# Scoring a core's own nodes on TensorE instead of by dot products on VectorE, in a graph-attention kernel

**Profile.** One profiled execution on the slowest core, in us unless ns is written; L12 is line 12 of the kernel. 1 busy time (PEld: TensorE's weight loads), 2 busy tenths in 40 slices (PEclk: granted clock), 3 DMA queues, 4 the chain that ended last, 5 costly groups with the idle time before them and its releaser, 6 DMA issues.

```text
span 199.2 us, 4693 instructions; the slowest of 8 cores (198.3 to 199.2 us)
## 1 busy us (share of the span) xinstructions
PE 193.1 (97%) x1710; PEld 171.9 (86%) x1710; DVE 166.5 (84%) x488; ACT 159.5 (80%) x366; POOL 23.7 (12%) x23
## 2 busy tenths in 40 slices
PE   8998999999999999999999999999999999999991
PEld 8997888888888888888888888888888888888871
DVE  0599989999999999999999999999999966015564
ACT  2788789898999999999999999999999800036653
POOL 1031922030300200030003000300210000000000
PEclk9999999999999999999999999999999999999998
DMA  5999999999999988986997689777550000000112
GB/s 123 213 355 328 401 298 327 314 337 329 306 280 296 336 283 270 294 303 235 308 314 263 253 290 313 266 271 247 211 211 5 0 0 3 0 0 30 53 53 79
DMA packets 7941, 43.80 MB, mean 220 GB/s; under 512 B 880, under 2 KB 1904, under 8 KB 3184
## 3 DMA queue, kind: packets, MB, share of 16 engines
q1 hardware_dynamic: 7776, 43.26, 66.3%
q10 hardware_dynamic: 144, 0.26, 0.5%
HBM read 42.47 MB, written 1.05 MB: 218 GB/s over the span
## 4 chain that ended last, share of the span: by engine, by line
PE 85%; DVE 7%; DMA 3%; issue 1%; ACT 1%; SPq 1%; DVEq 0%; ACTq 0%
PE acc L1069 28%; PE acc L1073 27%; PE acc L1071 27%; DMA x_own<-x_own_pairs 3%; DVE dot_out L718 3%; DVE arena L778 1%; PE acc L1102 1%; DVE arena L766 1%; DVE out_rows_sb L921 1%; SPq L388 1%; PE acc L1111 1%; PE acc L1114 1%; PE acc L1118 1%; DVE stats L678 0%; DVE x_plus L915 0%
## 5 line engine op out<-in xcount | busy, mean ns | idle before, releaser
L1069 PE MATMUL acc<-arena 128*128 128x257 f16 x512 | 139.1, 273 | 1.0 <-DVE arena L778 1.0
L1073 PE MATMUL acc<-arena 128*128 128x257 f16 x512 | 139.0, 273 | 0.0
L1071 PE MATMUL acc<-arena 128*128 128x257 f16 x512 | 137.5, 273 | 0.0
L778 DVE SCALAR_TENSOR_TENSOR arena<-r_bc,u_word,arena 128x1024 f32<-128x1024 f32 (+1 forms) x65 | 82.1, 1263 | 3.2 <-PE acc L1073 2.9
L475 ACT ACTIVATE arena<-arena 128x1024 bf16<-128x1024 int32 x64 | 66.4, 1042 | 0.0
L1069 PEld LDWEIGHTS acc<-arena 128*128 128x128 f16 x512 | 50.1, 98 | 7.9 <-DVE arena L778 1.8
L1073 PEld LDWEIGHTS acc<-arena 128*128 128x128 f16 x512 | 50.1, 98 | 6.2
L1071 PEld LDWEIGHTS acc<-arena 128*128 128x128 f16 x512 | 50.1, 98 | 6.2
L526 ACT ACTIVATE arena<-arena,value_scale 128x256 f16<-128x256 f32 x64 | 30.0, 495 | 2.9 <-DVE value_scale L747 2.8
L766 DVE SCALAR_TENSOR_TENSOR arena<-arena,value_scale 128x256 f16<-128x256 f32 x64 | 30.1, 481 | 0.7 <-ACT arena L526 0.7
L452 POOL TENSOR_TENSOR rstd<-var_eps,neg_half 128x8 f32<-128x8 f32 (+1 forms) x9 | 15.6, 1738 | 113.8 <-DVE var_eps L707 109.9
(11 more groups left out here) (73 smaller groups left out, 103.0 us busy)
## 6 DMA issues: line engine op xcount, KB each, us to landing
arena<-adj_columns SPq DMA_DIRECT2D x31, 1024.0 KB, 7.8
arena<-x_nodes SPq DMA_DIRECT2D x6, 1024.0 KB, 10.3
x_own<-x_own_pairs SPq DMA_DIRECT2D x4, 256.0 KB, 5.9
arena<-adj_columns SPq DMA_DIRECT2D x2, 512.0 KB, 9.3
arena<-x_nodes SPq DMA_DIRECT2D x2, 512.0 KB, 12.9
out_rows<-out_rows_sb SPq DMA_DIRECT2D x8, 128.0 KB, 1.7
score_sb<-w_columns_attn ACTq DMA_DIRECT2D x1, 258.0 KB, 5.6
w_sb<-w_rows SPq DMA_DIRECT2D x1, 256.0 KB, 8.0
```

The lines of the kernel that those rows point to most:

```text
L778: nc.vector.scalar_tensor_tensor(out=word[:, j % WORD_RING, rows], in0=r_bc[:, rows], scalar=u_word[:, j:j + 1], in1=mask[:, j % MASK_RING ...
L1069: nc.tensor.matmul(sums, high, value_high, start=(j == 0), stop=False)
L1071: last = nc.tensor.matmul(sums, high, value_rest, start=False, stop=False)
L1073: last = nc.tensor.matmul(sums, rest, value_high, start=False, stop=(j == TILES - 1))
```

**Starting point.**

- median of 3 runs: 201.34 us (201.31 to 201.42)
- profiled execution, span: 199.2 us, the slowest core (cores 198.3 to 199.2)
- PE busy: 193.1 us, 97%
- DVE busy: 166.5 us, 84%
- ACT busy: 159.5 us, 80%
- POOL busy: 23.7 us, 12%
- granted TensorE clock, mean of each core: 0.995 to 1.000
- the chain that ended last, by engine: PE 85%, DVE 7%, DMA 3%
- products of ones (L1033): 92 records, 13.7 us busy

**Task.**

```python
# x (8192, 256) f32, adj (8192, 8192) int32, W (256, 256), attn (512, 1)
f = jnp.maximum(_layernorm(x), 0.0)
h = f @ W
s1 = h @ attn[:256, 0]
s2 = h @ attn[256:, 0]
e = jax.nn.leaky_relu(s1[:, None] + s2[None, :], negative_slope=0.2)
e = jnp.where(adj > 0, e, -9e15)
out = x + jax.nn.elu(jax.nn.softmax(e, axis=1) @ h)
```

**Change tried.** TensorE now makes `wa` as a column (both halves, 128 features at a time). Each pair of own tiles is transposed on TensorE as soon as it is centred, copied to SBUF (the first two pairs by ScalarE, the last two by VectorE), and multiplied with the column, which gives s1 and s2 of a tile together. VectorE centres own tiles 6 and 7. The own group is one part of eight tiles, with one `pack`. The filling products are 13, 4+1+2+0+2, 4 and 3 instead of 15, 26 and 5. The first three tiles, not two, have their high parts added ahead of the rest. The order of ScalarE's masks, values and means in the opening differs slightly. The transfers keep their order. The later groups and the end of the kernel are computed as before.

```diff
-WARM_FIRST, WARM_SECOND, WARM_THIRD = 15, 26, 5
+TWO_PHASE = 3
+WARM_FIRST, WARM_OWN, WARM_ROWS, WARM_LAST = 13, (4, 1, 2, 0, 2), 4, 3
+PAIRS_BY_ACT = 2
+CENTRED_BY_ACT = 6
...
-        PARTS = ((0, 4), (4, 8), (8, 12), (12, 16)) + ...
+        PARTS = ((0, 8), (8, 12), (12, 16)) + ...
# ScalarE
-            for k in range(GROUP):
+            keep_wa_col()
+            for k in range(CENTRED_BY_ACT):
                 centre(0, k)
+            for i in range(PAIRS_BY_ACT):
+                keep_own_T(i)
             keep_wa()
             make_mask(0)
...
-            make_mask(1)
             exps(0)
             keep_r(0)
             value_high(0, 0)
             keep_r(1)
+            make_mask(1)
             value_high(0, 1)
+            make_mask(2)
             value_high(0, 2)
+            make_mask(3)
             mean_by_act(1, 0)
-            make_mask(2)
+            mean_by_act(1, 1)
             value_high(0, 3)
-            mean_by_act(1, 1)
-            make_mask(3)
             mean_by_act(1, 2)
-            exps(1)
             mean_by_act(1, 3)
# VectorE
+            def centre_own(k):
+                dve.wait_ge(mean_ready, FIRST_STEPS)
+                nc.vector.tensor_scalar(centred[:, 0, k, :], x_tile(k), neg_mean[:, k:k + 1], 0.0, ALU.add, ALU.max) \
+                    .then_inc(last_centred, 1)
+
+            def keep_own_T(i):
+                dve.wait_ge(own_T_done, i + 1)
+                nc.vector.tensor_copy(own_T[:, 2 * i:2 * i + 2, :, :], ps_own_T[i][:, :]).then_inc(dve_T_ready, 1)
...
                 measure(0, first)
                 measure(0, first + 1)
-                if i > 0:
-                    means(first - 2, first, i - 1)
-            means(GROUP - 2, GROUP, FIRST_STEPS - 1)
+                means(first, first + 2, i)
             for i in range(NORM_STEPS):
                 norm_step(0, i)
-            for k in range(GROUP):
-                dot_s1(k)
-            dve.wait_ge(s1_dotted, GROUP)
+            for k in range(CENTRED_BY_ACT, GROUP):
+                centre_own(k)
+            for i in range(PAIRS_BY_ACT, OWN_PAIRS):
+                keep_own_T(i)
+            dve.wait_ge(own_scored, 1)
             dve.wait_ge(rstd_ready, 1)
-            nc.vector.tensor_tensor(s1_own[:, :], raw_s1[:, :], rstd[:, 0:OWN], ALU.mult).then_inc(s1_ready, 1)
-            dve.wait_ge(wa_ready, 1)
-            dot_s2(0, 0)
+            nc.vector.tensor_tensor(s1_own[:, :], ps_own[:, :, 0], rstd[:, 0:OWN], ALU.mult).then_inc(s1_ready, 1)
+            nc.vector.tensor_tensor(s2_all[:, 0:GROUP], ps_own[:, :, 1], rstd[:, 0:GROUP], ALU.mult) \
+                .then_inc(s2_ready, 1)
...
-            for k in range(1, PARTS[0][1]):
-                dot_s2(0, k)
-            finish_s2(0)
-            for i in OWN_DOTTED_BEFORE:
-                dot_s2(0, i)
             pack(0)
...
                     if g == 0:
-                        if k == SCORED_AT:
-                            for i in OWN_DOTTED_AT:
-                                dot_s2(0, i)
-                            finish_s2(1)
-                        if k == PACK_AT:
-                            pack(1)
# TensorE
+            def transpose_own(i):
+                if i < OWN_PAIRS - 1:
+                    pe.wait_ge(centred_ready, 2 * i + 2)
+                else:
+                    pe.wait_ge(last_centred, GROUP - CENTRED_BY_ACT)
+                for k in (2 * i, 2 * i + 1):
+                    for c in range(KC):
+                        at = (k % 2 * KC + c) * PART
+                        last = nc.tensor.transpose(ps_own_T[i][:, at:at + PART],
+                                                   centred[:, 0, k, c * PART:(c + 1) * PART], ident[:, :])
+                last.then_inc(own_T_done, 1)
+
+            def score_own(i):
...
+                for k in (2 * i, 2 * i + 1):
+                    for c in range(KC):
+                        last = nc.tensor.matmul(ps_own[:, k, :], own_T[:, k, c, :], wa_col[:, c, :],
+                                                start=(c == 0), stop=(c == KC - 1))
+                return last
...
-            keep_clock_up(WARM_SECOND)
             pe.wait_ge(const_ready, 6)
+            for i in range(OWN_PAIRS):
+                keep_clock_up(WARM_OWN[i])
+                transpose_own(i)
+            pe.wait_ge(wa_col_ready, 1)
+            for i in range(OWN_PAIRS):
+                if i == OWN_PAIRS - 1:
+                    keep_clock_up(WARM_OWN[OWN_PAIRS])
+                last = score_own(i)
+            last.then_inc(own_scored, 1)
+            keep_clock_up(WARM_ROWS)
+            pe.wait_ge(wa_ready, 1)
             pe.wait_ge(r_word_ready, 2)
...
-                if j == 1:
-                    pe.wait_ge(high_ready, 2)
+                if 1 <= j < TWO_PHASE:
+                    pe.wait_ge(high_ready, j + 1)
                     for t in range(OWN):
                         add(j, t, ("high",))
                 pe.wait_ge(value_ready, j + 1)
                 for t in range(OWN):
-                    last = add(j, t, ("rest",) if j <= 1 else ("high", "rest"))
+                    last = add(j, t, ("rest",) if j < TWO_PHASE else ("high", "rest"))
```

More of the change, by code:

```diff
@@ L78 @@
 PACK_STEPS = 3
-WARM_FIRST, WARM_SECOND, WARM_THIRD = 15, 26, 5
+WARM_FIRST, WARM_OWN, WARM_ROWS, WARM_LAST = 13, (4, 1, 2, 0, 2), 4, 3
+OWN_PAIRS = GROUP // 2
+PAIRS_BY_ACT = 2
+CENTRED_BY_ACT = 6
 CHUNK = 1024
@@ L131, in build_program @@
         value_scale = sb("value_scale", [PART, TILES], FP32)
-        raw_s1 = sb("raw_s1", [PART, OWN], FP32)
+        wa_col = sb("wa_col", [PART, KC, 2], FP32)
         s1_own = sb("s1_own", [PART, OWN], FP32)
@@ L159, in build_program @@
                  "mask": MASK_RING * ROWS // 2, "word": WORD_RING * ROWS,
-                 "value": VALUE_RING * GROUP * VALUE_ROW}
+                 "value": VALUE_RING * GROUP * VALUE_ROW, "own_T": GROUP * F}
         GENERAL = TILES * F + 2 * N + 4 * CHUNK + 2 * 4 * PART
@@ L180, in build_program @@
         HIGH, REST = 0, 1
+        own_T = part_of("own_T").rearrange("p (b c i) -> p b c i", b=GROUP, c=KC)
         at = 0
@@ L203, in build_program @@
         ps_r = [acc[0], acc[OWN // 2]]
-        ps_wa = [acc[2][:, 0:F], acc[3][:, 0:F]]
+        ps_own_T = [acc[1], acc[2], acc[5], acc[6]]
+        ps_wa = acc[4][:, 0:F]
+        ps_wa_col = acc[3][:, 0:2 * KC].rearrange("p (c a) -> p c a", c=KC)
+        ps_own = acc[3][:, 2 * KC:2 * KC + 2 * GROUP].rearrange("p (k a) -> p k a", k=GROUP)
         ps_within = acc[0][:, F:F + 1]
@@ L227, in build_program @@
         centred_ready = sem("centred_ready")
-        s1_dotted = sem("s1_dotted")
+        last_centred = sem("last_centred")
+        wa_col_done = sem("wa_col_done")
+        wa_col_ready = sem("wa_col_ready")
+        own_T_done = sem("own_T_done")
+        act_T_ready = sem("act_T_ready")
+        dve_T_ready = sem("dve_T_ready")
+        own_scored = sem("own_scored")
         s2_dotted = sem("s2_dotted")
@@ L317, in act_measured @@
             return sum(BY_ACT[:n])
-        PARTS = ((0, 4), (4, 8), (8, 12), (12, 16)) + tuple((n * GROUP, (n + 1) * GROUP) for n in range(2, GROUPS))
+        PARTS = ((0, 8), (8, 12), (12, 16)) + tuple((n * GROUP, (n + 1) * GROUP) for n in range(2, GROUPS))
         PART_STARTS = {first: p for p, (first, _) in enumerate(PARTS)}
@@ L326, in last_part, with centred_by_act @@
         def last_part(n):
-            return n + 2
-        def chain_before(n):
-            return 2 * NORM_STEPS + 4 * PACK_STEPS + (n - 2) * (NORM_STEPS + PACK_STEPS)
+            return n + 1
         def chain_normed(p):
-            norms = (2, 2, 3, 4)[p] if p < 4 else (p - 1) * NORM_STEPS
+            norms = p + 2 if p < 3 else p * NORM_STEPS
             return p * PACK_STEPS + norms
+        def centred_by_act(end):
+            return end - (GROUP - CENTRED_BY_ACT) - GROUP // 2
         FIRST_STEPS = (GROUP - BY_ACT[0]) // 2
-        VALUES_FIRST = ((0,), (1, 2), (3,), (4,), (5,), (6,), (7,), ())
+        VALUES_FIRST = tuple((k,) for k in range(GROUP))
         VALUES_IN = ((0, 1), (2,), (3,), (4,), (5,), (6,), (7,), ())
@@ L352, in build_program @@
             + (((4,), (5,), (6,), (7,), (), (), (), ()),) * (GROUPS - 2)
-        OWN_DOTTED_BEFORE, OWN_DOTTED_AT = (4, 5), (6, 7)
-        SCORED_AT, PACK_AT, NORM_FIRST_AT, SCORED_FIRST_AT = 1, 3, 5, 6
+        NORM_FIRST_AT, SCORED_FIRST_AT = 5, 6
         SCORED_SECOND_AT, PACK_SECOND_AT = 2, 3
@@ L374, in load_x @@
                 if n - X_RING >= 1:
-                    sync.wait_ge(centred_ready, (n - X_RING + 1) * GROUP - GROUP // 2)
+                    sync.wait_ge(centred_ready, centred_by_act((n - X_RING + 1) * GROUP))
                 sync.dma_start(x_ring[:, (n - 1) % X_RING, :, :], x_dram[n - 1]).then_inc(x_loaded[(n - 1) % X_RING], 16)
@@ L453, in root @@
                     .then_inc(rstd_ready, 1)
-            root(0, GROUP, NORM_STEPS)
+            root(*PARTS[0], chain_normed(0))
```

(65 more changed lines are left out.)

**After the run.** Run time went up by 3.0%.

The changed kernel takes 207.99 us (206.03 to 208.49, four runs) against 201.38 us before: a ratio of 1.030, with a 95% interval of 1.025 to 1.035. It was forecast at 200.25 us. Executions in which one die ran at a lower clock throughout (226 us and more) are left out of every time here.

The account below looks back on a forecast made before the run. TensorE was taken to bound the kernel. An earlier start of the sums (1.07 us), with later tiles' gains and a few tenths lost to mask 1, counted as 1.1 us in all, giving 200.25 us, between 199.6 and 201.1 us.

Parts of the forecast that it names:

- an opening that would be 1.1 us shorter: Opening, before the main sums: the whole gain counted, 1.1 us, of which 1.07 us at the start of the sums.
- The end part is unchanged: End of the kernel, after the main sums: claimed to stay as before, adding nothing to the time.
- The first scores: Opening: claimed to come near 13.4 us, no earlier than the 13.34 us before.
- the last copy at 12.7 us: Opening: last transposes near 12.0 us, two copies one after the other to 12.7 us, then four products give the first scores.
- the second scores come right behind the first: Opening: second scores about 1.9 us earlier, so first weights start near 16.0 and sums near 16.75 instead of 17.82 us.
- The halved clock: First two tiles of the sums: TensorE at half rate, ending at 202.7 us; slower had a chance of 0.10.
- the 2.5 us named: First two tiles at half rate: some 2.5 us more, against 1.1 us less from the opening.
- pauses between small steps: TensorE in the opening: with fewer filling products it pauses between small steps, so the granted clock halves, some 2.5 us more.
- TensorE bounds the kernel: From 28 to 40 us TensorE is busy for all 12.00 us, so the opening can change when the sums begin.

**Why the prediction was wrong.**

The forecast was 200.25 us, from an opening that would be 1.1 us shorter and an end that would not change. The kernel takes 207.99 us, 6.6 us more than before. The main cause lies at the end of the program: TensorE's conditional branch there lasts 3.9 to 4.3 us instead of 0.39 us on every core. Of the 6.6 us this is about 3.4 us, 2.0 us are the halved TensorE clock, and 1.1 us are left for the later scores. That fits the trace: on the latest core with a full clock the last vector operation ends at 197.74 us, against 196.59 us on the latest core before. Beside runs of the kernel before that were taken together with the later experiments (201.95 us), the changed kernel (208.01 us) lost 6.1 us, which leaves 0.6 us for the scores. So even with the end unchanged the kernel would have been some 3 us slower by this sum, which is an estimate, and not 1.1 us faster.

**"The end part is unchanged" was the step that failed by the most.** The work there is the same, but the change puts 37 more TensorE instructions ahead of the branch. With 38 waits that do nothing put into the kernel before, ahead of the branch and behind its hint, the branch went from 0.39 to about 4.2 us and the kernel from 201.90 to 205.35 us. Moving only the code behind the branch by 37 instructions changed nothing (201.87 against 201.95 us), and the changed kernel with half of its score products left out, which puts 40 instructions fewer ahead of the branch, has the short branch again (0.39 us; 201.83 us in all). So it is the branch's own place in TensorE's stream of instructions: with 3,490 or 3,493 records ahead of it it was short, with 3,530 or 3,531 long. Where it turns, and whether it turns back further on, was not measured. In the long case an instruction packet of 16,384 bytes is fetched on q8 only after the branch has begun, 1.04 us after it on core 3; in the short case none is, from 181.0 us to the end of the span. The Trainium skill, "Runtime: NRT & Kernel Launch", section "Instruction fetch mechanics", says that instructions come in blocks of 16 KiB, that the next is fetched ahead, and that a taken branch to a target that is not at hand has to wait for its block. The trace agrees in the size of the packet and in its time; but moving the target, by 37 instructions in the kernel before and by 219 in the changed one, left the branch as it was. That the block which holds the branch itself takes the place of the target's in the order of fetching is my reading, and no run here shows it.

**The first scores, expected near 13.4 us and no earlier than before, were mis-sized by 2.7 us.** They came at 16.15 us on core 3. The sum had the last copy at 12.7 us and then four products. The copies were done at 12.99 us on core 3, but the products stand in one queue behind all transposes: sixteen of them, 0.23 us each (24 records, two to a product, in 2.74 us, from 12.04 us on), with two fillers ahead of the last four (0.69 us). They ended near 16.1 us. With half the products and those two fillers left out, the scores came at 13.24 us on that core and the sums began at 16.60 us. The number of columns hardly enters the price: 2 cost 2.74 us for 24 records and 64 cost 2.79 us.

**That the second scores come right behind the first, so that less time passes from scores to sums (a gain put at 1.07 us), was right as a mechanism.** On core 3 the time from the first scores to the first sum fell from 4.50 us (17.69 - 13.19) to 3.36 us (19.51 - 16.15), which is 1.14 us. It was outweighed by the 2.96 us by which the scores themselves came later. Of these, 0.54 us lie ahead of the transposes: the last statistics of the core's own tiles began at 10.48 us in this execution, against 9.94 us before.

**The halved clock had been named as the way to the other side**, at 202.7 us with one chance in ten. It happened on five of eight cores. It cost core 0 some 2.3 us (4.11 - 1.82 us, the two delays of the first sum). That this is close to the 2.5 us named is luck, for those were the first two tiles at half rate: here the slow stretch lay ahead of the sums, over the last score products and the spreading of the row factors, and when the sums began at 22.07 us the clock was full again. The reason named, pauses between small steps, was wrong too: on core 0 TensorE is busy without a break from 12 us until the clock falls, and on core 6 from 8 us. With score products of 64 columns, written to another PSUM buffer and all else equal, the clock stayed at 1.00 in the opening of every core and the time went from 208.01 to 205.97 us. Why narrow products let it fall on some cores and not on others stays open. The Trainium skill, "TensorE: Matmul & The Clock Gate", section "What's actually happening", calls the slow clock the default and says that activity releases it; the windows show a clock of 1.00 or 0.50, and values between only where it changes, and here a queue full of two-column products did not hold the upper one.

**That TensorE bounds the kernel, so that a shift of the first sum shifts the end, holds for a later start and only partly for an earlier one.** From the first sum to the first division of row sums core 0 took 157.80 us before and 157.62 us after. But with half the score products left out the sums began 0.74 us earlier on the slowest core (17.10 us) and it finished no earlier: masks waited 2.1 us for adjacency before 35 us, and TensorE stood idle for 0.85 us between 40 and 60 us, waiting for weights. Even with the scores on time, part of the forecast gain would probably have gone to the transfers; no run separates this part.

**What to carry to other kernels.**

Count the small products in a queue one by one: a 128x128 product in fp32 costs 0.23 us here for 2 columns as for 64, so sixteen of them are nearly 4 us, and what is last in the queue sets when the result comes. In a kernel that ends in a branch over unused code, compare the time from the last operation to the end of the span before and after a change; 37 instructions in the opening, or 38 among the sums, moved it by some 3.4 us. And when work goes to TensorE in narrow products, look at the granted clock of every core, not of one: it fell on five of eight, and the slowest core is the metric.

**What the runs showed of the hardware that was not expected.**

- The same conditional branch of TensorE takes 0.39 us or 3.9 to 4.4 us by its place in the stream, on all eight cores alike. ScalarE, VectorE and SyncE took under 0.1 us for theirs in every run.
- TensorE's clock can fall while the profile shows no idle time on it: under two-column fp32 products with new weights each, but not under products with 64 columns in their place.
- The fall is not the same on all cores of one program: in the profiled execution of the changed kernel it came on cores 0, 1, 4, 6 and 7, and with unused code added on all but core 4.
- Thirty-eight waits that had long been met cost some 3.4 us in the kernel, although the sums they stood among did not end later by more than the cores differ anyway: 195.9 to 197.8 us for the last vector operation, against 195.8 to 197.1 us in the kernel before with unused code added.
